# A graph network on one core: finer degree comparisons, row sums of the early steps on ScalarE, and five pieces of work moved

### Which function is being tuned?

```python
# x: 6250 x 128; src, dst: 206250 node numbers, sorted by dst, self loops among them
# edge_attr_128, edge_attr_128_n2: 206250 x 128 (keys and values of layer 1)
def layer0(h, src, dst):                       # graph convolution
    h = (h @ W_lin) @ W_gcn
    src, dst = concat(src, loops), concat(dst, loops)
    deg = segment_sum(ones, dst)
    norm = rsqrt(deg)[src] * rsqrt(deg)[dst]
    out = segment_sum(h[src] * norm[:, None], dst) + b_gcn
    return relu(layernorm(out) * gamma + beta)

def layer1(h, k_edges, v_edges, src):          # attention over the edges of a node, 4 heads
    q, k, v = h @ Wq + bq, k_edges @ Wk + bk, v_edges @ Wv + bv
    score = einsum("ehd,ehd->eh", q[src], k) * scale
    attn = segment_softmax(score, src)
    return segment_sum(v * attn, src) @ Wo + bo

x = x + layer0(relu(layernorm(x)), src, dst)
x = x + layer1(relu(layernorm(x)), edge_attr_128, edge_attr_128_n2, src)
```

### What was edited?

The degree comparisons with the nodes are cut in four pieces instead of two, those with the tiles in two instead of one. Up to step 46 VectorE writes both halves of a step's products with one multiplication each, and ScalarE sums all eight rows; before, it summed seven and VectorE the eighth. The first key gathers move from GpSimd's step 31 to its step 34 (`SENT_BY`). The node numbers of the first three steps are loaded in the first block, as soon as they are cast; the totals of part 0 are summed and read a little later; an array of lane counts is written in another order of its axes (`by_lane`). In layer 1 the wait for the last rows sent stands five units later.

```diff
--- before.py
+++ after.py
@@ -117,7 +117,7 @@
 OTHERS = 2
 TURNS = 3
 POOL_STEPS = (114, 136)
-SENT_BY = ((0, 0), (56, 38), (STEPS, 114))
+SENT_BY = ((0, 0), (56, 41), (STEPS, 114))
 LATE = POOL_STEPS[1] + KRING
 OUT_RING, OUT_LAG = 4, 2
 OUT_ENDS = (0, 16, 32, 40, 46, N // P)
@@ -256,6 +256,9 @@
     sp.dma_start(m["table_k"][E:E + P, :], m["pad_keys"][:, :]).then_inc(m["pads_stored"], 16)
     for i in range(KRING):
         load_rows(m, sp, i, m["rows_loaded"])
+    sp.wait_ge(m["keys_cast"], 2)
+    for i in range(KRING):
+        load_numbers(m, sp, i)
 
 
 def load_key(m, sp, name, to, loaded):
@@ -396,8 +399,9 @@
     c(dve.memset(lanes[:, :, 0:1], 0.0))
     c(dve.tensor_reduce(lanes[:, :, 1:slots].rearrange("p l s -> p s l"), m["own"][:, 2 * part:2 * part + 2, :, :, :].rearrange("p h s c l -> p (h s) l c"), AX_X, ALU.add))
     c(dve.tensor_tensor_scan(past.rearrange("p l s -> p (l s)"), lanes.rearrange("p l s -> p (l s)"), zeros[:, 0:slots * LOS], 0.0, ALU.add, ALU.add))
-    c(dve.tensor_tensor(lanes[:, :, :], past[:, :, :], past[:, :, 0:1].to_broadcast([HM, LOS, slots]), ALU.subtract))
-    c(dve.tensor_tensor(spread[:, :, :, :], lanes[:, :, :].rearrange("p l (s a) -> p s a l", a=1).to_broadcast(shape),
+    by_lane = m["by_lane"][:, :, :]
+    c(dve.tensor_tensor(by_lane.rearrange("p s l -> p l s"), past[:, :, :], past[:, :, 0:1].to_broadcast([HM, LOS, slots]), ALU.subtract))
+    c(dve.tensor_tensor(spread[:, :, :, :], by_lane.rearrange("p s (a l) -> p s a l", a=1).to_broadcast(shape),
                         m["delta"][:, :].rearrange("p (a h b) -> p a h b", a=1, b=1).to_broadcast(shape), ALU.mult))
     rows = spread.rearrange("p s h l -> p s (h l)")[:, :, 0:STILES]
     c(dve.tensor_tensor_scan(start, rows[:, STREAMS, :], zeros[:, 0:STILES], 0.0, ALU.add, ALU.add))
@@ -589,7 +593,6 @@
         def _(pe):
             count_sources(nc, m, pe)
             first_counters(m, pe, 0)
-            total_sums(m, pe, 0)
 
 
 
@@ -708,7 +711,7 @@
         for i in range(POOL_STEPS[0] + KRING):
             if i >= KRING:
                 load_rows(m, sp, i, m["rows_loaded"])
-            load_numbers(m, sp, i)
+                load_numbers(m, sp, i)
             if i == 6:
                 sp.wait_ge(m["planes_ready"], 1)
                 sp.dma_start(m["table_k"][0:P * W, :].rearrange("(p j) k -> p j k", p=P), m["planes"][:, 0:W, :]).then_inc(m["planes_stored"], 16)
@@ -719,7 +722,7 @@
 
             for h in range(2):
                 act.wait_ge(m["selected"], 2 * i + h + 1)
-                for k in range(STREAMS // 2 - h * FUSED):
+                for k in range(STREAMS // 2 - (h * FUSED if i >= FIRST_HOT else 0)):
                     at = m["products"][:, h, k, :]
                     last = nc.scalar.activation(at, at, ACT.Identity, accum_out=m["place_f"][:, i % 2, h * STREAMS // 2 + k:h * STREAMS // 2 + k + 1])
                 last.then_inc(m["half_summed"], 1)
@@ -814,7 +817,7 @@
                 at = slice(h * RANK_BANKS // 2, (h + 1) * RANK_BANKS // 2)
                 dve.wait_ge(m["ranked"], 2 * i + h + 1)
                 need(dve, m["half_summed"], 2 * i - 1 + h)
-                if h == 0:
+                if h == 0 or i < FIRST_HOT:
                     dve.tensor_tensor(m["products"][:, h, :, :].rearrange("p (b s) t -> p b (s t)", b=RANK_BANKS // 2), m["banks"][:, at, 0:LANES_BANK],
                                       m["among"][i % AMONG].rearrange("p (b x) -> p b x", b=RANK_BANKS)[:, at, :], ALU.mult).then_inc(m["selected"], 1)
                     continue
@@ -880,7 +883,7 @@
             need(dve, m["deg_summed"], j - 1)
             if j == 0:
                 dve.wait_ge(m["planes_stored"], 32)
-            for hot_n, which, n, parts in ((m["hot_p"], 0, P, HOT_PARTS), (m["hot_t"], 1, NT, 1)):
+            for hot_n, which, n, parts in ((m["hot_p"], 0, P, FINE_PARTS), (m["hot_t"], 1, NT, HOT_PARTS)):
                 for x in range(0, HC, HC // parts):
                     last = dve.tensor_tensor(hot_n[:, k, x:x + HC // parts, :].rearrange("p c (n w) -> p c n w", w=2),
                                              m["iota_l"][:, 0:n].rearrange("p (a n w) -> p a n w", a=1, w=2).to_broadcast([P, HC // parts, n // 2, 2]),
@@ -962,9 +965,8 @@
 
         for i in range(STEPS):
             rank(i)
-            if i == 0:
+            if i == 1:
                 part_totals(m, dve, c, 0)
-            if i == 1:
                 for h in range(2):
                     own_counts(m, dve, c, 1, h)
                 first_rows(m, dve, c, 1)
@@ -1108,6 +1110,8 @@
                 groups(j)
             group_sums(i)
             count(i)
+            if i == 0:
+                total_sums(m, pe, 0)
             if i == 2:
                 first_counters(m, pe, 1).then_inc(m["lanes_summed"], 1)
             if i == 4:
@@ -1650,7 +1654,7 @@
             sp.wait_ge(m["G_stored"][v], len(range(v, NT, GSTS)) * 16)
         sp.wait_ge(m["x_stored"], NT // BATCH_T * 16)
         for n in range(UNITS):
-            if n == STILES:
+            if n == STILES + PART_USUAL[0]:
                 for i in range(STEPS, STEPS + KRING):
                     sp.wait_ge(m["rows_sent"][i % KRING], sent_before(i))
             rows(n)
@@ -2237,6 +2241,7 @@
                 m["bv_rows"] = x[:, at + 7 * D:at + 8 * D]
                 assert at + 8 * D <= N // P * D
                 at = COLS
+                m["by_lane"] = parts[0:HM, at + 2 * (STREAMS + 1) * LOS:at + 3 * (STREAMS + 1) * LOS].rearrange("p (s l) -> p s l", l=LOS)
                 m["lanes"], m["past_lanes"] = (parts[0:HM, at + k * (STREAMS + 1) * LOS:at + (k + 1) * (STREAMS + 1) * LOS].rearrange("p (l s) -> p l s", l=LOS) for k in range(2))
                 m["cnt_s"], m["start_s"], m["end_s"] = (work[:, i * 2 * STILES:(i + 1) * 2 * STILES].rearrange("p (k t) -> p k t", k=2) for i in range(3))
                 at = 6 * STILES
```

### Where does the old version spend its time?

How to read it: one execution, slowest core, us unless ns; L and a number is a source line. 1 busy time by engine, 2 the same in 40 slices (tenths; PEclk the granted TensorE clock), 3 DMA queues, 4 the chain that set the end, 5 groups by cost and what they waited for, 6 DMA issues and landing times.

```text
span 3073.2 us, 64695 instructions
## 1 busy us (share of the span) xinstructions
PE 2590.6 (84%) x20446; PEld 1915.6 (62%) x20446; DVE 2481.9 (81%) x6202; ACT 1894.9 (62%) x6134; POOL 1961.9 (64%) x1877
## 2 busy tenths in 40 slices
PE   4446665888888888888472999999999999999998
PEld 3224442555555555555241888888888887888888
DVE  7899998999999999998991555555555557888887
ACT  2234447888888888887352555555555555666663
POOL 4777876777777777777777688888888870000000
PEclk7557676999999999999676999999999999999999
DMA  4765653656656666666899999999999988777761
GB/s 106 233 191 174 184 171 103 199 182 193 195 180 199 185 194 192 182 195 199 276 292 281 357 381 380 380 380 383 380 380 381 380 322 245 221 222 222 223 189 44
DMA packets 551841, 751.20 MB, mean 244 GB/s; under 512 B 192202, under 2 KB 427806, under 8 KB 551498
## 3 DMA queue, kind: packets, MB, share of 16 engines
q1 hardware_dynamic: 418590, 433.31, 46.5%
q0 software_dynamic: 96160, 291.60, 25.3%
q10 hardware_dynamic: 36748, 22.08, 2.4%
HBM read 500.16 MB, written 246.06 MB: 243 GB/s over the span
## 4 chain that ended last, share of the span: by engine, by line
PE 53%; DVE 21%; POOL 8%; issue 6%; DMA 6%; ACT 3%; ACTq 0%; SPq 0%; POOLq 0%; DVEq 0%
PE bank L1724 12%; PE bank L1695 12%; POOL table_s L646 8%; PE bank L1706 6%; PE bank L1715 6%; PE bank L1099 5%; DVE parts L885 4%; DVE xres L949 3%; PE bank L1684 3%; PE bank L994 3%; DVE among_all L414 3%; PE bank L1080 3%; DVE row_base L818 2%; DMA ring<-sources 2%; DVE row_base L822 2%
## 5 line engine op out<-in xcount | busy, mean ns | idle before, releaser
L646 POOL DMA_INDIRECT table_s<-ring,place x1612 | 1778.1, 1103 | 497.2 <-issue 450.8
L724 ACT ACTIVATE row_base<-row_base 128x196 f32<-128x196 f32 x1414 | 495.9, 355 | 170.5 <-DVE row_base L818 155.6
L1759 ACT COPY exT<-bank 128x384 f32<-128x384 f32 x596 | 267.9, 483 | 330.0 <-PE bank L1715 328.0
L1800 DVE TENSOR_REDUCE gmax<-bank 128x1 f32<-128x384 f32 (+1 forms) x400 | 301.4, 754 | 205.3 <-PE bank L1695 195.9
L1724 PE MATMUL bank<-kv_rows,exT 128*128 128x129 f32 x3576 | 465.8, 275 | 0.4 <-DVE agg L1830 0.3
L1695 PE MATMUL bank<-kT,G 128*128 128x512 f32 (+2 forms) x1192 | 463.8, 498 | 0.6 <-ACT kT L1752 0.6
L763 ACT CAST work<-bank 128x392 bf16<-128x392 f32 x784 | 353.3, 501 | 148.1 <-PE bank L1080 137.3
L1724 PEld LDWEIGHTS bank<-kv_rows,exT 128*128 128x128 f32 x3576 | 431.4, 192 | 0.7 <-DVE agg L1830 0.5
L1752 ACT COPY kT<-bank 128x384 f32<-128x384 f32 x596 | 288.4, 485 | 228.7 <-PE bank L1706 211.5
L1099 PE MATMUL bank<-parts,work 128*128 128x384 bf16 x2401 | 422.2, 326 | 0.0
L1080 PE MATMUL bank<-xres 128*128 128x98 bf16 x3136 | 249.2, 211 | 121.8 <-ACT work L763 73.6
(11 more groups left out here) (291 smaller groups left out, 3872.3 us busy)
## 6 DMA issues: line engine op xcount, KB each, us to landing
kv_rows<-table_s SPq DMA_DIRECT2D x196, 816.0 KB, 6.8
ring<-in_kv SPq DMA_DIRECT2D x278, 512.0 KB
kv_rows<-table_s SPq DMA_DIRECT2D x204, 408.0 KB, 4.0
ring<-in_kv POOLq DMA_DIRECT2D x124, 512.0 KB, 7.7
table_s<-ring,place POOLq DMA_INDIRECT x1612
G<-G_dram SPq DMA_DIRECT2D x400, 64.0 KB
G_dram<-gst ACTq DMA_DIRECT2D x50, 256.0 KB, 4.5
x_dram<-xres ACTq DMA_DIRECT2D x5, 640.0 KB
```

What stands on the lines that cost most here:

```text
L646: pool.indirect_dma_start(out=m["table_s"], out_offset=bass.IndirectOffsetOnAxis(ap=m["place"][0:n, i, k:k + 1], axis=0), in_=m["ring"][0: ...
L724: last = nc.scalar.activation(at, at, ACT.Identity, accum_out=m["place_f"][:, i % 2, h * STREAMS // 2 + k:h * STREAMS // 2 + k + 1])
L1800: dve.tensor_reduce(gmax, of_scores(n), AX_X, ALU.max).then_inc(m["reduced"], 1)
```

### How fast was the old version?

| | |
|---|---|
| Median of three runs | 3074.87 us |
| Profiled execution: time, span of its core | 3074.91 us, 3073.2 us |
| Mean granted TensorE clock | 0.914 of full |
| PE busy | 2590.6 us (84%) |
| DVE busy | 2481.9 us (81%) |
| ACT busy | 1894.9 us (62%) |
| POOL busy | 1961.9 us (64%) |

### Faster or slower?

New time over old: 1.0125, so slower.

The changed kernel took 3113.64 us in the median of four runs (3104.22 to 3123.27), the kernel before 3075.2 us in four. The ratio is 1.0125, with a 95% interval from 1.0091 to 1.0159: slower by about 38 us, where 3046 us was forecast. The times of the changed kernel spread over 19 us, those of before over 2.5 us.

What follows compares the result with a forecast made beforehand. The prediction took GpSimd's scatters to bound the kernel until the first part's rows are sent, with TensorE waiting. From 3075 us it took 23 us for the later gather and 6 us for late rows: 3046 us, range 3032 to 3064.

Steps and rivals of the forecast that it cites:

- That the kernel follows GpSimd to the start of layer 1, and that TensorE's wait there hides a later VectorE: Until layer 1 starts, TensorE waits for GpSimd's rows; its 53.6 us wait there hides a later VectorE.
- That shorter VectorE pieces may bring GpSimd from 1.51 to 1.46 us a scatter: Degree counting: shorter VectorE pieces may bring GpSimd's scatters from 1.51 to 1.46 us each.
- That the start rows come some 10 us later: At the first key gather: start rows 10 us later; pieces add 22 us, moved sum saves up to 7 us.
- That the gather three steps later fills GpSimd's stop of 23.7 us for the start rows: GpSimd ahead of the first key gather: 24 scatters, 35 us of work, fill the stop; 23 us come back.
- That 6 us come back where layer 1 waits for the late rows: In layer 1, rows already sent may load before the late ones, for a gain of 6 us.
- The sum: Whole kernel: 3075 less 23 less 6 is 3046 us.
- The strongest other side named: Start rows 40 us later, GpSimd held too, stop 5 us longer than the filling: 3082 us; chance of slower 0.06.

### Why was the prediction wrong?

**The cause of the slowdown is that the shorter degree comparisons kept GpSimd's scatters waiting.** A scatter is one of GpSimd's indirect DMAs, each of which sends 128 rows to their sorted places. With the comparisons alone back in their old pieces, and all else of the change kept, the kernel took 3047.17 us instead of 3113.64 us. While degrees are counted (200 to 440 us), GpSimd issued 159 scatters before, 111 after the change, and 157 with the old pieces. A scatter of 0.97 us lasted up to 8.87 us, and ended only when VectorE's row did, its uninterrupted run of comparisons: in the traces of all eight kernels 80 scatters of this stretch took over 2 us, and every one of them ended 0.84 or 0.85 us after the end of a row. The profiled executions let the loss be followed step by step (the first key gather is GpSimd's first indirect DMA that fetches keys for layer 0; part 0 is what has to be sent before layer 1 may start):

| | before | changed | changed, old pieces |
|---|---|---|---|
| first scatter, us | 67.45 | 64.93 | 64.66 |
| scatters ahead of the first key gather | 256 | 280 | 280 |
| first key gather, us | 475.20 | 549.85 | 490.85 |
| scatter 1088, the last of part 0, us | 1678.03 | 1712.63 | 1654.07 |
| first TensorE work on sorted rows, us | 1689.95 | 1724.46 | 1665.92 |
| end of the last scatter, us | 2527.75 | 2561.93 | 2503.90 |
| span, us | 3073.2 | 3102.5 | 3046.0 |

Between the two right columns the gather is 59.0 us apart, layer 1's start 58.5 us, and the span 56.5 us. (The medians are 66 us apart; the profiled execution of the changed kernel was its fastest.) A delay of GpSimd in the degree stage goes through to the end nearly undiminished. TensorE's mean granted clock, 0.914 before and 0.904 after, is not the loss: from TensorE's first work on sorted rows to the end, the changed kernel is the quicker one, 1378.0 us against 1383.3 us.

- **That the kernel follows GpSimd to the start of layer 1, and that TensorE's wait there hides a later VectorE.** Right. In the changed kernel VectorE stood still 50.9 us for its first key rows, and TensorE still had to wait 31.9 us for GpSimd's rows.
- **That shorter VectorE pieces may bring GpSimd from 1.51 to 1.46 us a scatter.** This step failed, in sign. 1.46 us is the rate of the later stage, where comparisons are cut in quarters and halves, and the step took it for an effect of the size of the pieces. That stage differs in more than this: its rows last at most 5.8 us, against 8.8 us in the changed degree stage, and the longest scatter from 600 to 1400 us took 3.56 us. In the degree stage a row of 28 pieces runs without a gap, and 240 us over 111 scatters is 2.16 us each.
- **That the start rows come some 10 us later, because the pieces cost VectorE up to 22 us and the moved sum (the eighth, summed by ScalarE instead of VectorE) gives back up to 7 us.** Right. The last cast of the start rows was at 474.76 us before, 482.12 us in the changed kernel and 467.82 us with the old pieces: the pieces cost VectorE 14.3 us, and the rest of the change gives back 6.9 us. What was missed is the price on GpSimd, which came to the gather 59.0 us later for the pieces.
- **That the gather three steps later fills GpSimd's stop of 23.7 us for the start rows.** The mechanism is right and hidden in the changed kernel, since GpSimd arrived there 50 us after the key rows were wanted. With the old pieces the stop vanished. With the old pieces and the early gather it was 25.5 us and the kernel took 3063.71 us, so the move is worth 16.5 us, where 23 us was forecast. A single scatter of the kernel with the old pieces and the late gather took 7.58 instead of 0.97 us in the profiled execution, which may be that difference; no run shows it apart.
- **That 6 us come back where layer 1 waits for the late rows.** Somewhat too high. From TensorE's first work on sorted rows to the end it was 1383.3 us before (3073.2 less 1689.95), 1378.0 us in the changed kernel and 1380.1 us with the old pieces: 3 to 5 us. No run has the moved wait alone.
- **The sum.** 3046 us was forecast for the change, and 3047.17 us is what it takes without its short pieces. That the two are so near is in part luck: the forecast counted the pieces' price on VectorE in, its 23 us for the gather were 16.5 us, and the rest of the change gave 9.1 us instead of 6 us.
- **The strongest other side named.** It had GpSimd held by the pieces too, but priced only through a VectorE 40 us late, at 3082 us. VectorE was 7 us late and GpSimd did the harm. Its sum does not come out either: 23.7 plus 40 less 35 leaves a stop of 28.7 us, 5 us longer than the old stop and not than the filling, and 3075 plus 5 is 3080 us.

The moved sum adds to it. With the eighth sum back on VectorE and the short pieces kept, the kernel took 3077.58 us, and 138 scatters were issued in the stretch. Short pieces alone in the kernel before gave 130 scatters and 3089.34 us. The sum's move takes one multiplication and two smaller operations per step, all reading PSUM, and puts one longer multiplication in their place. The traces show what this does. After a held scatter, which ends 0.85 us past its row, come 0.30 us, a scatter of 0.97 us and 0.30 us again, so the scatter after that begins 2.42 us past the row's end. With the moved sum and the short pieces the next row began in some steps only 1.69 us after the last, which puts that scatter 0.73 us into the next row. All 24 scatters of the stretch that began 0.73 or 0.74 us into a row were held for the rest of it, 5 in the changed kernel at 8.86 us each, 14 in the kernel with the nodes in quarters and the tiles whole, and 5 in the one with both in halves. With the eighth sum on VectorE the next row came at least 1.82 us after the last, and no scatter began there. The five are 44 us of the 117 us of held scatters in the changed kernel; with the eighth sum back on VectorE the held ones came to 74 us in all. So the moved sum does its harm by bringing the rows nearer together; this is worked out from the traces and not tested apart.

The Trainium skill, page "SBUF — State Buffer", section "Who interferes with whom", says that VectorE and GpSimd share a pair of SBUF ports, that one blocks the other for a whole instruction, and that a `tensor_tensor` with both inputs in SBUF contends with a GpSimd instruction that reads SBUF. The traces agree as far as VectorE holding GpSimd goes: the comparisons of the rows are such instructions, and the scatters, which take their row numbers from SBUF, grow from 0.97 to 8.87 us. What they add is that the block lasted over more than 20 instructions and not one. The same section reports a probe in which `tensor_tensor` did not stall a DMA, and infers that it leaves the making of DMA descriptors alone. Here indirect DMAs issued by GpSimd did last until the row of comparisons ended. Whether their read of the row numbers or the making of their descriptors was held, no run separates.

What stays open is what makes a scatter that begins at one point of a row wait for the rest of it, when others get through. Size of the pieces alone does not order the kernels: 157 scatters with nodes in halves and tiles whole, 128 with both in halves, 111 with quarters and halves, 78 with quarters and the tiles whole. What the traces show is the point: the 24 at 0.73 and 0.74 us were held, while the 9 that began 0.66 to 0.69 us and the 18 that began 0.77 to 0.84 us into a row got through, 26 of these 27 beside node pieces of 1024 columns, and 16 rows of the changed kernel let scatters through before one was held. With the old pieces the scatters fell into step with the batches of comparisons, both 1.69 us apart, at 1.38 us each; with the short pieces they came about 1.3 us apart in batches of 1.9 us, and so met many points of a row. That this drift is why short pieces hold more is likely, not tested.

### What carries over to other kernels?

Where GpSimd issues the DMAs that set the end, cutting VectorE's SBUF-to-SBUF work finer can cost GpSimd far more than VectorE: read the duration of single GpSimd instructions on the timeline beside VectorE's rows, in the very stage that is changed. An instruction that lasts until a neighbour's row ends is a wait that no list of waits shows; its marks are a busier engine with fewer instructions. A rate read in another stage is no price for this one while the stages differ in more than what is changed. A combined change is best taken apart before it is dropped: here one line of it lost 66 us and hid 26 us that the rest had won.

### What did the runs show of the hardware that was not expected?

- An indirect DMA issue of 0.97 us on GpSimd can be held through the rest of an uninterrupted row of VectorE comparisons, 8.87 us at most in the changed kernel. All 80 held scatters ended 0.84 or 0.85 us after their row.
- Whether it is held hangs on when it begins within the row: 24 of 24 that began 0.73 or 0.74 us into the row were held, and those at 0.66 to 0.69 us and 0.77 to 0.84 us, 26 of 27 beside node pieces of 1024 columns, were not.
- With the tile comparisons whole beside node quarters the holding kept itself going, one scatter of 8.6 us in a 10.2 us step for 14 of 23 rows, and the kernel took 3157.37 us.
- Two kernels in which some scatters are held spread from run to run: 35 us over ten runs with halves of 400 columns and 44 us with the eighth sum on VectorE, against 7 us over 15 runs of the kernel before.
